# Cross-attention and block-quantised FFN on eight cores: attention from fp32 products in strips of the array, against bf16 high and low parts

## The chip, the cores and the metric

The kernel runs on all 8 NeuronCores of one Trainium2 chip. Every core has 512 of the 4,096 query rows; two cores share a context. Nothing is exchanged between cores. The metric is the device time of the slowest core in microseconds, lower is better. Before the change it is 74.55 us, the median of three runs (73.64 to 75.91).

## What is computed

```python
x = x + attention(layernorm(x), ctx_1024)       # 16 heads of 16, 77 keys, softmax over keys, then @ Wo.T + bo
x = x + ffn(layernorm(x))                       # 256 -> 1024, exact gelu, -> 256
# ffn: lowprec_linear quantises input and weight in blocks of 32 (shared exponent, 3 mantissa bits)
scores = einsum('bhqd,bhkd->bhqk', Q, K) / sqrt(16)
weights = softmax(scores)
attn = einsum('bhqk,bhkd->bhqd', weights, V)
```

All is fp32. The block quantisation rounds, so that small errors of the attention can move a value to another step: hence products of fp32 accuracy.

## The kernel before

One program per core, written by hand: five streams of instructions (`@block.sync`, `gpsimd`, `tensor`, `scalar`, `vector`), each in the order in which it stands in the code, tied by semaphores. A core's 512 tokens are four tiles of 128 (t = 0 to 3) in two halves (u = 0, 1) of 256. Heads come in two groups (g) of 8, since 8 heads of 16 fill 128 partitions.

TensorE first runs `warm()` (L373, nine products of an idle operand, `WARM` on L56), then keys (L384), fp32 transposes of the normalised x (L392), and the query projection `q_project` (L403). Queries and keys are split into a bf16 high part and a low part (`q_hi`, `q_lo`, `kb_hi`, `kb_lo`); `q_minus_high` subtracts the high part in PSUM by a product with the negative identity (L411). `kb_hi` and `kb_lo` hold every head's keys with all other heads' rows at zero, so one product over 128 rows gives two heads x 64 keys, or eight heads x 16 slots for the last 13 keys ("rest").

`max_scores` (L431) makes bf16 scores with tokens on partitions, from which VectorE takes each head's negated maximum (`maxima`, L956); `max_transpose` turns them and ScalarE copies them (`maxT`). `scores(u, n)` has ten units per half: high x high, low x high, high x low (L455 to L457) and a product that subtracts the maximum with a selector of 16 rows (L458). ScalarE takes the exponential of two units at a time (L767), VectorE forms its low part (`p_low`, L951), and `pv(t, f)` (L481 to L483) multiplies: probabilities are stationary, values (2 x 16 columns and two columns of ones for the sums) move. VectorE divides, `attn_transpose` (L494) turns the result, ScalarE copies it, and `wo_project` (L502, L504) projects.

Biases are added by a product of three rows of ones with three bf16 parts of the bias (L502, L548, L592, L609, L616). GpSimd rounds the feed-forward weights (L313, L316) between the roots of the layer norms. The feed-forward part is `ffn1` (L548, L550), gelu, rounding, `hq_transpose` (L584) and `ffn2` (L592 to L596).

Of the kernel before, what the change touches and what calls it, by code (L numbers as in the profile page):

```python
# [34 lines left out]
P = 128  # L35
# [14 lines left out]
UNITS = G * (1 + GH // 2)  # L50
VW = 2 * DH + 2
# [4 lines left out]
WARM = 9  # L56
BF_AT, BO_AT, BP_AT, BV_AT = 0, HID, HID + D, HID + 2 * D
BIAS_ROWS = (HID + 3 * D) // P
MAX_ORDER = [(i, 2 * g + k) for g in range(G) for i in range(2) for k in range(2)]
# [9 lines left out]
assert 0 < REST <= SLOT and GH * SLOT == P and HB * SUB == P  # L69

CTX_COLS = KEYS + P
ID32, RMASK = 0, P
C32 = P + GH + 2
ID16, HMASK, FOLD = 0, P, P + GH
FOLD_AT = P - P // MC
NEG_ID = FOLD + 2 * P - P // MC
C16 = NEG_ID + P


def xattn_ffn(nc, x, ctx, wk, wq, wv, wo, bias, row_bias, w_fc, w_proj, const32, const16, select, out):  # L80
    es = ExitStack()
    with es:
# [6 lines left out]

        c32 = sb("c32", [P, C32])  # L90
        c16 = sb("c16", [P, C16], BF16)
        sel = sb("sel", [H, H * SLOTS], BF16)
        ident, row_mask, parity = c32[:, 0:P], c32[:, RMASK:RMASK + GH], c32[:, RMASK + GH:]
        ident_bf, head_mask, neg_ident = c16[:, 0:P], c16[:, HMASK:HMASK + GH], c16[:, NEG_ID:]
        x_in = sb("x_in", [P, NT, D])
        ctxT = sb("ctxT", [P, KC, CTX_COLS])
        wkT, wqT, wvT, woT = (sb(n, [P, KC, D]) for n in ("wkT", "wqT", "wvT", "woT"))
        b_in = sb("b_in", [P, 2, G])
# [3 lines left out]
        b_rows = sb("b_rows", [3, BIAS_ROWS * P], BF16)  # L102
        ones = sb("ones", [3, P], BF16)
# [3 lines left out]
        k_hi = sb("k_hi", [P, G, KEYS], BF16)  # L107
        k_lo = sb("k_lo", [P, G, KEYS], BF16)
        kb_hi = sb("kb_hi", [P, G, GH * SLOTS], BF16)
        kb_lo = sb("kb_lo", [P, G, GH * SLOTS], BF16)  # L110
        v_main = sb("v_main", [P, PAIRS, VW])
        v_rest = sb("v_rest", [P, G, GH // 2, VW])
        vm_part = [sb(f"vm_part{n}", [P, PAIRS, VW], BF16) for n in range(2)]
        vr_part = [sb(f"vr_part{n}", [P, G, GH // 2, VW], BF16) for n in range(2)]

# [46 lines left out]
        Q0, SC0, MX0, PV0 = 0, 2, 4, 6  # L162
# [3 lines left out]
        ld = {n: sem(f"{n}_loaded") for n in ("x0", "x1", "c32", "c16", "sel", "ctx", "wk", "wq", "wv", "wo", "bias", "bf", "wf0", "wf1", "wp")}  # L166
# [35 lines left out]
        def blocks_of(kb, n):  # L202

            return ((kb[:, n, 0:GH * MAIN].rearrange("p (h k) -> p h k", h=GH), slice(0, MAIN)),
                    (kb[:, n, GH * MAIN:].rearrange("p (h k) -> p h k", h=GH)[:, :, 0:REST], slice(MAIN, KEYS)))

        def max_bank(u, s):

            return MX0 + s % 2 if u else SC0 + s % 4

        def masked(k):
            shape = [P, GH, k.shape[1]]
            return k.unsqueeze(1).to_broadcast(shape), head_mask.unsqueeze(2).to_broadcast(shape)
# [20 lines left out]
        def _(sp):  # L234
            for name, dst, src in (("x0", x_in[:, 0:2, :], x[:, 0:2, :]), ("ctx", ctxT[:, :, :], ctx), ("wk", wkT[:, :, :], wk),
                                   ("x1", x_in[:, 2:4, :], x[:, 2:4, :]), ("wq", wqT[:, :, :], wq), ("wf0", wf_nat[:, 0:HID], w_fc[:, 0:HID]),
                                   ("sel", sel[:, :], select), ("wv", wvT[:, :, :], wv), ("wf1", wf_nat[:, HID:], w_fc[:, HID:]),
                                   ("wo", woT[:, :, :], wo)):
                sp.dma_start(dst, src).then_inc(ld[name], 16)

            sp.wait_ge(s_bpart, 4)
            for n in range(3):
                sp.dma_start(b_rows[n:n + 1, :].rearrange("o (m n) -> o m n", m=BIAS_ROWS), b_part[n][:, :]).then_inc(ld_rows, 16)
# [1026 lines left out]
```

## Time and profile before

| | |
|---|---|
| Three timed runs | 74.55 median (73.64 to 75.91) us |
| Span of the profiled execution, slowest core (core 1) | 73.5 us; the others 70.1 to 71.9 |
| TensorE busy (PE) | 61.6 us, 84%, 472 instructions |
| TensorE weight loads (PEld) | 38.1 us, 52% |
| VectorE busy (DVE) | 52.9 us, 72%, 127 instructions |
| ScalarE busy (ACT) | 36.3 us, 49%, 75 instructions |
| GpSimd busy (POOL) | 39.4 us, 54%, 57 instructions |
| Share of TensorE in the chain that ended last | 69%, DMA 11% |

The span runs from a core's first to its last instruction in one profiled execution. A busy engine is one that executes something; a product's busy time overlaps with that of the next, so the step from start to start tells what a product costs in a dense stretch. One fp32 product appears as two records.

### The profile page before, as it was taken

What the parts mean: (1) busy time and instruction counts of PE and PEld (TensorE: products, weight loads), DVE (VectorE), ACT (ScalarE), POOL (GpSimd) and SP (SyncE); (2) the same over time, 40 slices, a digit from 0 to 9 for tenths busy, and PEclk for the clock granted to TensorE, in tenths of its full rate; (3) what the DMA queues carried; (4) which work ended last, traced back from release to release, by engine and by line L of the source; (5) the groups of instructions that cost most, each with busy time, mean ns of one, the idle gap of its engine ahead of it and who ended that gap; (6) DMA issues with size and microseconds to landing.
All of it is one profiled execution on the core that took longest, in us unless ns stands there. A gap on an engine that the chain in (4) does not pass through costs nothing.

```text
span 73.5 us, 1678 instructions; the slowest of 8 cores (70.1 to 73.5 us)
## 1 busy us (share of the span) xinstructions
PE 61.6 (84%) x472; PEld 38.1 (52%) x472; DVE 52.9 (72%) x127; ACT 36.3 (49%) x75; POOL 39.4 (54%) x57
## 2 busy tenths in 40 slices
PE   0990069799999996999999999999999989997950
PEld 0320066677476752565466567786725313675730
DVE  2000536877979199999938999888779999999130
ACT  4200005125622776126432566787996859886900
POOL 5100222979505599997294995389873264673000
PEclk9999855555899999999999999999999999999999
DMA  0368998930078000000000000000000000002222
GB/s 0 86 127 255 275 213 195 385 142 1 5 210 366 9 0 0 0 0 9 0 9 0 0 0 0 0 0 9 0 0 4 0 0 0 0 9 71 71 71 71
DMA packets 2600, 4.76 MB, mean 65 GB/s; under 512 B 514, under 2 KB 1424, under 8 KB 2464
## 3 DMA queue, kind: packets, MB, share of 16 engines
q1 hardware_dynamic: 2132, 4.46, 20.4%
q10 hardware_dynamic: 460, 0.21, 1.1%
q8 instruction: 4, 0.07, 0.3%
q14 instruction: 4, 0.03, 0.2%
HBM read 4.13 MB, written 0.52 MB: 63 GB/s over the span
## 4 chain that ended last, share of the span: by engine, by line
PE 69%; DMA 11%; issue 6%; DVE 6%; ACT 3%; SPq 1%; DVEq 0%; ACTq 0%
DMA wkT<-wk 11%; PE ps L403 8%; PE ps L504 6%; PE ps L458 5%; PE ps L596 4%; PE ps L431 4%; PE ps L550 4%; PE ps L455 3%; PE ps L584 3%; PE ps L481 3%; PE ps L384 3%; PE ps L456 2%; PE ps L457 2%; PE ps L548 2%; PE ps L517 2%
## 5 line engine op out<-in xcount | busy, mean ns | idle before, releaser
L767 ACT ACTIVATE prob<-ps 128x512 f32<-128x512 f32 x10 | 6.0, 597 | 8.9 <-PE ps L458 8.8
L951 DVE TENSOR_TENSOR p_lo<-prob 128x512 bf16<-128x512 f32 x10 | 10.1, 1026 | 0.0
L956 DVE TENSOR_REDUCE neg_max<-ps 128x4 bf16<-128x308 f32 x16 | 6.8, 468 | 2.5 <-PE ps L431 2.5
L258 POOL TENSOR_TENSOR rstd<-mv,neg_half 128x1 f32<-128x1 f32 (+1 forms) x6 | 3.6, 608 | 9.0 <-DVE mv L941 6.7
L219 POOL TENSOR_TENSOR hq<-hid,h_mag 128x768 bf16<-128x768 f32 (+1 forms) x4 | 5.5, 1372 | 5.4 <-DVE h_mag L924 5.4
L403 PE MATMUL ps<-xnT,wqT 128*128 128x256 f32 x16 | 6.0, 525 | 0.6 <-ACT xnT L745 0.6
L313 POOL TENSOR_TENSOR wf_nat<-wf_nat,w_mag 128x512 f32<-128x512 f32 x4 | 4.6, 1156 | 3.3 <-DVE w_mag L924 3.3
L313 POOL TENSOR_TENSOR wp_nat<-wp_nat,w_mag 128x512 f32<-128x512 f32 x4 | 4.6, 1158 | 2.8 <-DVE w_mag L924 2.8
L458 PE MATMUL ps<-maxT,sel 16*128 16x256 bf16 x20 | 5.6, 278 | 0.0
L384 PE MATMUL ps<-ctxT,wkT 128*128 128x77 f32 x8 | 2.0, 423 | 4.3 <-DMA wkT<-wk 4.3
L788 ACT ACTIVATE hid<-ps 128x512 f32<-128x512 f32 x8 | 4.8, 601 | 1.5 <-PE ps L550 1.4
L455 PE MATMUL ps<-q_hi,kb_hi 128*128 128x256 bf16 x20 | 5.5, 276 | 0.0
L931 DVE BATCH_NORM_STATS2 stats<-x_in 128x6 f32<-128x256 f32 x4 | 1.5, 418 | 5.5 <-DMA x_in<-x 5.5
L457 PE MATMUL ps<-q_hi,kb_lo 128*128 128x256 bf16 x20 | 5.5, 272 | 0.0
L456 PE MATMUL ps<-q_lo,kb_hi 128*128 128x256 bf16 x20 | 5.4, 272 | 0.0
L377 PE MATMUL ps<-idle 128*128 128x512 bf16 x9 | 3.7, 592 | 1.9 <-DVE idle L1087 1.9
L920 DVE TENSOR_REDUCE h_mag<-hid 128x16 f32<-128x512 f32 x8 | 5.2, 675 | 0.0
L751 ACT ACTIVATE k_hi<-ps,b_in 128x77 bf16<-128x77 f32 x2 | 0.7, 326 | 9.3 <-PE ps L384 9.3
L431 PE MATMUL ps<-kb_hi,q_hi 128*128 128x256 bf16 (+1 forms) x32 | 4.4, 246 | 0.9 <-DVE neg_max L956 0.7
L810 ACT ACTIVATE hqT<-ps 128x512 bf16<-128x512 bf16 x8 | 4.7, 596 | 0.9 <-PE ps L584 0.9
L316 POOL TENSOR_TENSOR wf_q<-wf_nat,w_mag 128x512 bf16<-128x512 f32 x4 | 4.7, 1182 | 0.6
L316 POOL TENSOR_TENSOR wp_q<-wp_nat,w_mag 128x512 bf16<-128x512 f32 x4 | 4.7, 1180 | 0.6
(129 smaller groups left out, 172.0 us busy)
## 6 DMA issues: line engine op xcount, KB each, us to landing
wf_nat<-w_fc SPq DMA_DIRECT2D x2, 512.0 KB, 9.7
wp_nat<-w_proj SPq DMA_DIRECT2D x1, 1024.0 KB, 5.1
x_in<-x SPq DMA_DIRECT2D x2, 256.0 KB, 7.5
out<-y SPq DMA_DIRECT2D x4, 128.0 KB, 1.8
wkT<-wk SPq DMA_DIRECT2D x1, 256.0 KB, 7.8
wqT<-wq SPq DMA_DIRECT2D x1, 256.0 KB, 9.2
wvT<-wv SPq DMA_DIRECT2D x1, 256.0 KB, 8.3
woT<-wo SPq DMA_DIRECT2D x1, 256.0 KB, 8.8
```

Source lines behind the costliest of these rows:

```text
L219: return engine.tensor_tensor(hq[:, t, cols].rearrange("p (b k) -> p b k", k=BLK), hid[:, t, cols].rearrange("p (b k) -> p b k", k=BLK), h ...
L313: g.tensor_tensor(w, w, m, ALU.add).then_inc(s_wadd, 1)
L316: g.tensor_tensor(dst, w, m, ALU.subtract).then_inc(s_wq, 1)
L403: i = mm(ps[:, Q0 + n, 0:HALF], wqT[:, k, n * P:(n + 1) * P], xnT[:, k, half(u)], start=(k == 0), stop=(k == KC - 1))
L431: last = mm(dst[:, :, keys], q_hi[:, c // 2, tok(2 * u + i)], k[:, 4 * (c % 2):4 * (c % 2) + 4, :], start=True, stop=True)
L455: mm(dst, kb_hi[:, g, cols], q_hi[:, g, half(u)], start=True, stop=False)
L456: mm(dst, kb_hi[:, g, cols], q_lo[:, g, half(u)], start=False, stop=False)
L457: mm(dst, kb_lo[:, g, cols], q_hi[:, g, half(u)], start=False, stop=False)
L458: i = mm(dst, sel[:, at:at + P], maxT[:, half(u)], start=False, stop=True)
L767: a(prob[:, u, 2 * f:2 * f + 2, :].rearrange("p a n -> p (a n)"), ps[:, SC0 + (5 * u + f) % 2, :], ACT.Exp, scale=DH ** -0.5).then_inc(s_e ...
L951: v.tensor_tensor(p_lo[:, u, units, :], prob[:, u, units, :], p_hi[:, u, units, :], ALU.subtract).then_inc(s_plo, 1)
L956: v.tensor_reduce(neg_max[:, 2 * u + i, 4 * c:4 * c + 4], ps[:, max_bank(u, s), 0:4 * KEYS].rearrange("p (h k) -> p h k", h=4), AX.X, ALU. ...
```

## The change

Attention is computed from fp32 operands. Queries (`q`), keys (`kb`, `kr`), probabilities (`prob`) and values are kept in fp32; the high and low parts, the subtractions on VectorE and `q_minus_high` go. In `kb` only two heads share a strip of 32 rows (`pair_mask`), so score maxima and main scores are products over 32 rows, four strips one after another with outputs in four banks. Probabilities now move, past stationary values and stationary selectors (`sum_main`, `sum_rest`, `spread`): four products write four strips of 32 output partitions. The result comes out with features on partitions, so the four transposes go; the reciprocals of the sums are spread by a selector product, and ScalarE copies the unnormalised result. Ones and bias rows get 128 rows, zero from the fourth on. `WARM` is 20. The constants become one transfer with most selectors built on GpSimd, x comes in three transfers, and the order on all engines is rewritten around it. In the feed-forward part only the bias products and the place of the fold matrix differ.

```diff
-WARM = 9
+WARM = 20
...
-        b_rows = sb("b_rows", [3, BIAS_ROWS * P], BF16)
-        ones = sb("ones", [3, P], BF16)
+        b_rows = sb("b_rows", [P, BIAS_ROWS * P], BF16)
+        ones = sb("ones", [P, P], BF16)
...
-            for name, dst, src in (("x0", x_in[:, 0:2, :], x[:, 0:2, :]), ("ctx", ctxT[:, :, :], ctx), ("wk", wkT[:, :, :], wk),
-                                   ("x1", x_in[:, 2:4, :], x[:, 2:4, :]), ("wq", wqT[:, :, :], wq), ("wf0", wf_nat[:, 0:HID], w_fc[:, 0:HID]),
...
+            for t in range(2):
+                sp.dma_start(x_in[:, t, :], x[:, t, :]).then_inc(ld[f"x{t}"], 16)
+            for name, dst, src in (("wk", wkT[:, :, :], wk), ("wq", wqT[:, :, :], wq), ("x23", x_in[:, 2:4, :], x[:, 2:4, :]),
...
             g.memset(ones[:, :], 1.0).then_inc(s_zero, 1)
+            g.memset(b_rows[:, :].bitcast(F32), 0.0).then_inc(s_zero, 1)
...
+            def max_products(t, parts, bank):
+
+                for g in range(G):
+                    for j in parts:
+                        rows = slice(j * BLK, (j + 1) * BLK)
+                        i = mm(ps[:, bank + j - parts[0], g * 2 * KEYS:(g + 1) * 2 * KEYS], q[rows, g, tok(t)],
+                               kb[rows, g, :, :].rearrange("p k i -> p (k i)"), start=True, stop=True)
+                i.then_inc(s_ms, 1)
...
-                mm(dst, kb_hi[:, g, cols], q_hi[:, g, half(u)], start=True, stop=False)
-                mm(dst, kb_hi[:, g, cols], q_lo[:, g, half(u)], start=False, stop=False)
-                mm(dst, kb_lo[:, g, cols], q_hi[:, g, half(u)], start=False, stop=False)
-                i = mm(dst, sel[:, at:at + P], maxT[:, half(u)], start=False, stop=True)
...
+            def scores_main(u):
...
+                for g in range(G):
+                    cols = slice(g * HALF, (g + 1) * HALF)
+                    for n, (keys, against) in enumerate(((kb[:, g, 0:MAIN, :], q[:, g, half(u)]), (sel_main[:, g, :, :], maxT[:, half(u)]))):
+                        for j in range(GP):
+                            rows = slice(j * BLK, (j + 1) * BLK)
+                            i = mm(ps[:, FILL_BANK[MAIN_FILLS[u][j]], cols], keys.rearrange("p k i -> p (k i)")[rows, :], against[rows, :], start=(n == 0), stop=(n == 1))
...
-                    mm(dst, hi, values[0], start=(n == 0), stop=False, skip_group_check=True)
-                    mm(dst, hi, values[1], start=False, stop=False, skip_group_check=True)
-                    i = mm(dst, lo, values[0], start=False, stop=(j > 0), skip_group_check=True)
...
+                for v in range(WAYS):
+                    mm(ps[:, PV0 + 1, 0:P], sum_rest[:, v, :, :, :, :].rearrange("p j r w i -> p (j r w i)"), way(u, x, v), start=(v == 0), stop=False, skip_group_check=True)
+                for g in range(G):
+                    mm(ps[:, PV0, g * HALF:(g + 1) * HALF], v_rest[:, g, :, :].rearrange("p h d -> p (h d)"), prob[:, x, g, :], start=(g == 0), stop=False, skip_group_check=True)
...
+            def attend_main(u):
+
+                pe.wait_ge(s_exp, exps_to(MAIN_FILLS[u][-1]))
+                for v in range(WAYS):
+                    for j, x in enumerate(MAIN_FILLS[u]):
+                        i = mm(ps[j * BLK:(j + 1) * BLK, PV0 + 1, 0:P], sum_main[:, v, :, :, :].rearrange("p r w i -> p (r w i)"), way(u, x, v),
+                               start=False, stop=(v == WAYS - 1), skip_group_check=True)
+                i.then_inc(s_sum, 1)
+                for g in range(G):
+                    for j, x in enumerate(MAIN_FILLS[u]):
+                        i = mm(ps[j * BLK:(j + 1) * BLK, PV0, g * HALF:(g + 1) * HALF], v_main[:, GP * g + j, :], prob[:, x, g, :],
+                               start=False, stop=True, skip_group_check=True)
+                i.then_inc(s_pv, 1)
```

TensorE's order in the middle of the program. Before, a stretch with two units of scores (L455 to L458) between steps of the maxima (L431):

```order
L431 MATMUL ps<-kb_hi,q_hi 128x4x64
L431 MATMUL ps<-kb_hi,q_hi 128x4x13
L455 MATMUL ps<-q_hi,kb_hi 128x256
L456 MATMUL ps<-q_lo,kb_hi 128x256
L457 MATMUL ps<-q_hi,kb_lo 128x256
L458 MATMUL ps<-maxT,sel 128x256
L455 MATMUL ps<-q_hi,kb_hi 128x256
L456 MATMUL ps<-q_lo,kb_hi 128x256
L457 MATMUL ps<-q_hi,kb_lo 128x256
L458 MATMUL ps<-maxT,sel 128x256
```

In the changed program, from the scores of half 1 to its first output projections (L475 main scores, L517 sums, L522 values, L531 spreading of the reciprocals, L544 and L546 the projection):

```order
L475 MATMUL ps<-q,kb 128x256 x4
L475 MATMUL ps<-maxT,sel_main 128x256 x4
L475 MATMUL ps<-q,kb 128x256 x4
L475 MATMUL ps<-maxT,sel_main 128x256 x4
L517 MATMUL ps<-prob,sum_main 32x128 x16
L522 MATMUL ps<-prob,v_main 32x256 x8
L531 MATMUL ps<-rsum,spread 128x128 x4
L544 MATMUL ps<-b_rows,ones 128x256
L546 MATMUL ps<-woT,attnT 128x256 x2
L544 MATMUL ps<-b_rows,ones 128x256
L546 MATMUL ps<-woT,attnT 128x256 x2
```

Eight main units of a half are now one block, and the projection follows the attention of its half at once. VectorE's start, before (L931 statistics of a pair of x tiles, L917 their normalisation, L1062 and later rows the keys):

```order
L1087 MEMSET idle 128x512
L931 BN_STATS stats<-x_in 128x6 x2
L936 BN_AGGR mv<-stats 128x2 x2
L941 TENSOR_SCALAR mv<-mv 128x2
L917 TENSOR_SCALAR xn<-x_in,mv,rstd 128x256 x2
L1062 SCALAR_TENSOR_TENSOR k_lo<-ps,b_in,k_hi 128x77
L931 BN_STATS stats<-x_in 128x6 x2
```

and in the changed program, where the same two operations are on L915 and L901:

```order
L1063 MEMSET idle 128x512
L915 BN_STATS stats<-x_in 128x6 x2
L920 BN_AGGR mv<-stats 128x2 x2
L925 TENSOR_SCALAR mv<-mv 128x2
L915 BN_STATS stats<-x_in 128x6 x2
L901 TENSOR_SCALAR xn<-x_in,mv,rstd 128x256 x2
```

The statistics of tiles 2 and 3 now stand ahead of the first normalisation. GpSimd's start in the changed program, behind ten memsets and the two casts; the root of the first layer norm is L268 (before, the six memsets were followed by it at once):

```order
L333 COPY sum_main<-row_masks 128x4x2
L334 COPY sum_rest<-row_masks 128x16x2
L335 COPY spread<-ident 128x128
L268 TENSOR_TENSOR rstd<-mv,neg_half 128x2
L319 CAST b_part<-b_f 14x128
```

The three copies stand there four times, once for each of the four ways.

## Rows read from the trace of the kernel before

**Rows 1.** Cores: span and mean granted TensorE clock.
```profile
core 1: 73.5 us, clock 0.930
core 6: 70.1 us, clock 0.951
```

**Rows 2.** Windows of core 1: length, busy time (count) by engine, granted clock, DMA.
```profile
0.00:13.33 13.33, 6.54 (x22) 3.64 (x22) 4.08 (x15) 2.70 (x5) 3.06 (x13) 0.82 0.70 172
13.33:24.04 10.71, 10.54 (x51) 7.43 (x51) 8.97 (x18) 3.45 (x8) 6.85 (x13) 0.74 0.46 173
24.04:53.45 29.41, 28.18 (x288) 18.47 (x288) 25.24 (x57) 17.28 (x33) 22.09 (x26) 1.00 0.01 2
53.45:71.30 17.85, 16.29 (x114) 8.55 (x114) 14.61 (x39) 12.86 (x30) 7.37 (x8) 1.00 0.07 23
```

**Rows 3.** Timeline of core 1, TensorE's start: start, duration us, what [idle before].
```profile
1.87 3.73 PE L377 MATMUL ps<-idle 128*128 128x512 bf16 x9 [1.87 <-DVE idle L1087]
9.89 1.96 PE L384 MATMUL ps<-ctxT,wkT 128*128 128x77 f32 x8 [4.29 <-DMA wkT<-wk]
11.64 1.06 PE L392 MATMUL ps<-c,xn 128*128 128x128 f32 x4
13.33 3.75 PE L403 MATMUL ps<-xnT,wqT 128*128 128x256 f32 x8 [0.63 <-ACT xnT L745]
```

**Rows 4.** Timeline, TensorE: one unit of scores and the next unit's start.
```profile
35.40 0.28 PE L455 MATMUL ps<-q_hi,kb_hi 128*128 128x256 bf16 x1
35.52 0.27 PE L456 MATMUL ps<-q_lo,kb_hi 128*128 128x256 bf16 x1
35.62 0.27 PE L457 MATMUL ps<-q_hi,kb_lo 128*128 128x256 bf16 x1
35.83 0.28 PE L458 MATMUL ps<-maxT,sel 16*128 16x256 bf16 x1
36.04 0.28 PE L455 MATMUL ps<-q_hi,kb_hi 128*128 128x256 bf16 x1
```

**Rows 5.** Timeline, TensorE: pv of tile 1, and a transpose of the result.
```profile
38.13 0.19 PE L481 MATMUL ps<-vm_part,prob 128*128 128x34 bf16 x1
...
39.10 0.27 PE L455 MATMUL ps<-q_hi,kb_hi 128*128 128x256 bf16 x1
...
41.17 0.44 PE L494 MATMUL ps<-c,attn 128*128 128x128 f32 x2
41.45 0.27 PE L455 MATMUL ps<-q_hi,kb_hi 128*128 128x256 bf16 x1
```

**Rows 6.** Timeline, TensorE: three steps of the maxima, then a projection.
```profile
20.81 0.58 PE L431 MATMUL ps<-kb_hi,q_hi 128*128 128x256 bf16 x6
21.22 1.11 PE L403 MATMUL ps<-xnT,wqT 128*128 128x256 f32 x4
```

**Rows 7.** Timeline, TensorE: output projection of tile 0.
```profile
43.34 0.28 PE L502 MATMUL ps<-b_rows,ones 3*128 3x256 bf16 x1
43.55 1.13 PE L504 MATMUL ps<-woT,attnT 128*128 128x256 f32 x4
44.51 0.18 PE L481 MATMUL ps<-vm_part,prob 128*128 128x34 bf16 x1
```

**Rows 8.** Timeline, TensorE: values of the main keys, first pass and second's start.
```profile
22.26 0.24 PE L609 MATMUL ps<-b_rows,ones 3*64 3x128 bf16 x1
22.43 0.65 PE L611 MATMUL ps<-wvT,ctxT 128*64 128x128 f32 x4
23.01 0.24 PE L609 MATMUL ps<-b_rows,ones 3*64 3x128 bf16 x1
```

**Rows 9.** Timeline of core 0, TensorE: keys and first transposes.
```profile
7.57 1.09 PE L384 MATMUL ps<-ctxT,wkT 128*128 128x77 f32 x8 [1.98 <-DMA wkT<-wk]
8.49 0.96 PE L392 MATMUL ps<-c,xn 128*128 128x128 f32 x4
```

**Rows 10.** Groups by line, VectorE: shapes, count, busy us, mean ns, idle before.
```profile
L951 DVE TENSOR_TENSOR p_lo<-prob 128x512 bf16<-128x512 f32 x10 | 10.1, 1026 | 0.0
L956 DVE TENSOR_REDUCE neg_max<-ps 128x4 bf16<-128x308 f32 x16 | 6.8, 468 | 2.5 <-PE ps L431 2.5
```

**Rows 11.** Timeline of core 1: VectorE's and GpSimd's start.
```profile
7.23 0.75 DVE L931 BATCH_NORM_STATS2 stats<-x_in 128x6 f32<-128x256 f32 x2 [5.50 <-DMA x_in<-x]
...
9.58 0.73 DVE L917 TENSOR_SCALAR xn<-x_in,mv,rstd 128x256 f32<-128x256 f32 x2 [0.97 <-POOL rstd L258]
...
10.29 0.20 POOL L305 COPY v_main<-c 128x16 f32<-128x16 f32 x1 [0.82 <-DMA c<-const]
```

More of the change, by code:

```diff
@@ L49 @@
 REST = KEYS - MAIN
-UNITS = G * (1 + GH // 2)
-VW = 2 * DH + 2
+GP = GH // 2
+FILLS = NH * (GP + 1)
+MAIN_FILLS = [[0, 1, 2, 3], [6, 7, 8, 9]]
+REST_FILL = [4, 5]
+EXP_ORDER = [0, 4, 1, 2, 3, 5, 6, 7, 8, 9]
+FILL_BANK = [2, 3, 4, 5, 7, 1, 2, 3, 4, 5]
+WAYS = 2 * G
+VW = 2 * DH
 BLK = 32
@@ L68, with xattn_ffn @@
 POW_BF16 = 2.0 ** (7 - M_BITS)
[L69 to L74, printed above, removed]
+assert 0 < REST <= SLOT and GH * SLOT == P and HB * SUB == P and GP * BLK == P
+CTX_COLS = MAIN + SLOT
+RMASK, HMASK, PMASK, MAX_AT = P, P + GH + 2, P + 2 * GH + 2, P + 2 * GH + 4
+REST_AT = MAX_AT + 2 * G
+BIAS_AT = REST_AT + G * GH
+FOLD16 = BIAS_AT + 4 * G
+C16 = FOLD16 + P // MC
 FOLD_AT = P - P // MC
-NEG_ID = FOLD + 2 * P - P // MC
-C16 = NEG_ID + P
-def xattn_ffn(nc, x, ctx, wk, wq, wv, wo, bias, row_bias, w_fc, w_proj, const32, const16, select, out):
+FOLD_COLS = 2 * P - P // MC
+def xattn_ffn(nc, x, ctx, wk, wq, wv, wo, row_bias, w_fc, w_proj, const, out):
     es = ExitStack()
@@ new lines, in scores_rest @@
+            def scores_rest(u):
+                if u:
+                    pe.wait_ge(s_mTc, 2)
+                    pe.wait_ge(s_mx, 6)
+                else:
+                    pe.wait_ge(s_sel, 2)
+                    pe.wait_ge(s_kr, G)
+                    pe.wait_ge(s_vr, 1)
+                for g in range(G):
+                    dst = ps[:, FILL_BANK[REST_FILL[u]], g * HALF:(g + 1) * HALF]
+                    mm(dst, kr[:, g, :, :].rearrange("p h s -> p (h s)"), q[:, g, half(u)], start=True, stop=False)
+                    i = mm(dst, sel_rest[:, g * GH:(g + 1) * GH, :].rearrange("p h s -> p (h s)"), maxT[:, half(u)], start=False, stop=True)
+                i.then_inc(s_sc, 1)
@@ L497, in wo_project, with spread_reciprocals @@
+            def spread_reciprocals(u):
+                pe.wait_ge(s_rcp, u + 1)
+                for v in range(WAYS):
+                    at = (v % G) * HALF + (v // G) * P
+                    i = mm(ps[:, PV0 + 1, at:at + P], spread[:, v, :, :, :].rearrange("p j i d -> p (j i d)"), rsum[:, u, :], start=True, stop=True)
+                i.then_inc(s_bc, 1)
             def wo_project(t):
@@ L676, in _ @@
-            pv(1, 4)
-            scores(1, 6)
-            scores(1, 7)
-            attn_transpose(0)
-            scores(1, 8)
-            scores(1, 9)
-            pv(2, 0)
-            attn_transpose(1)
+            max_scores_part(2, 1)
+            scores_rest(0)
+            max_scores_part(3, 0)
+            max_scores_part(3, 1)
+            attend_rest(0)
+            max_transpose(1)
+            scores_rest(1)
+            scores_main(1)
+            attend_main(0)
+            spread_reciprocals(0)
@@ L684, in _ @@
             wo_project(0)
-            for f in range(1, 4):
-                pv(2, f)
+            wo_project(1)
+            attend_rest(1)
+            attend_main(1)
             weight_transpose(0, 0)
-            pv(2, 4)
-            wo_project(1)
-            pv(3, 0)
-            pv(3, 1)
-            attn_transpose(2)
-            for f in range(2, 5):
-                pv(3, f)
+            spread_reciprocals(1)
             weight_transpose(0, 1)
             wo_project(2)
-            attn_transpose(3)
+            wo_project(3)
@@ L698, in _ @@
             weight_transpose(1, 0)
-            wo_project(3)
             xq_transpose(0)
```

604 lines of the change are left out of this document (253 added, 351 removed).

## The prediction

> **What bounds the kernel now.** I read the table of cores first, then the busy time by stage, then TensorE's timeline inside the stages, and last the groups of instructions by line. The slowest core spans 73.5 us and the fastest 70.1 [rows 1]; the three timed runs have a median of 74.55, so 1.05 us lie around the span, and I add that at the end. The stages [rows 2] show three different limits. Up to 13.33 us the core waits for inputs: TensorE is busy 6.54 us, of which 3.7 are the nine idle products [rows 3]. From there to 53.45, where the first feed-forward product starts, TensorE is busy 38.7 of 40.1 us, so its work is the time. In the last 17.85 us it is busy 16.29, while VectorE has 14.61 and ScalarE 12.86: still TensorE, with company. In 13.33 to 24.04 its granted clock is 0.74 in the mean, which is 2.8 us of full-clock work lost in 10.7.
>
> So the sum is one of TensorE's time between 13.33 and 53.45, then of the two ends.
>
> **What the change takes out of TensorE.** A unit of scores is four products: three bf16 ones of 256 columns and one with 16 rows. From one unit to the next it is 0.64 us [rows 4]; 20 units are 12.9. The first three follow at 0.11 us, but the 16-row one starts 0.21 after its predecessor and its successor 0.21 after it: each change of the number of rows costs about 0.10. Probabilities times values: units 0 to 7 of one tile take 0.97 (38.13 to 39.10), the last two six products of 0.025, so 1.12 a tile and 4.5 for four [rows 5]. Transposes of the result: 0.28 a tile (41.17 to 41.45), 1.1 in all [rows 5]. Score maxima: three steps in 0.41, 16 steps 2.2 [rows 6]. Four subtractions of the high part at 0.11: 0.4. Together 21.1 us at full clock.
>
> **What it puts in.** An fp32 product of 256 columns: two of them, in four records, take from 43.55 to 44.51, so 0.48 [rows 7]. Of 128 columns: two in 0.58, so 0.29 [rows 8]. Of 77 columns: eight records, which are four products, in 0.92 at full clock, 0.23 each [rows 9]; 154 columns lie between, 0.32. The products that use the whole array can be priced from these: scores of the rest keys 4 x (0.48 + 0.11) = 2.4; attend_rest twice (4 x 0.29 + 2 x 0.48) = 4.2; spreading the reciprocals 8 x 0.29 = 2.3.
>
> The others use a quarter of the array each: 32 score maxima products and 16 main score products on strips of 32 rows, 32 sum and 16 value products on strips of 32 output columns, always four strips in turn (two for the partial maxima). No row here shows two strips at work at once, so bounds stand for them. Low: a group of four costs one product. Maxima 8 x 0.32 = 2.6, main scores 4 x (0.48 + 0.11) = 2.4, attend_main twice (4 x 0.29 + 2 x 0.48) = 4.2. High: each waits for the last. Maxima 32 x 0.32 = 10.2, main scores 16 x 0.59 = 9.4, attend_main 2 x (16 x 0.29 + 8 x 0.48) = 17.0. Between them is the loading of weights: [rows 9] give 0.115 us per record with 128 stationary columns and few moving ones, and a maxima tile has 16 such records, 1.84 us, four tiles 7.4. I take the strips as working together but the loads as partly seen: maxima 3.4, main scores 2.8, attend_main 4.2. Seventeen changes of shape at 0.10 [rows 4] add 1.7. In all 2.4 + 4.2 + 2.3 + 3.4 + 2.8 + 4.2 + 1.7 = 21.0, against 21.1 out: **-0.1**. So I read the new attention as no less work for TensorE than the old; it is VectorE that loses ten subtractions of 10.1 us in total [rows 10].
>
> The Trainium skill (TensorE: Matmul & The Clock Gate, part 3, "Packing small matmuls") measures four row strips with 512 columns at 3.07 times the speed of one after another and three column strips at 2.38 times. By that the three strip terms (36.6 one after another) would be near 12 to 13 us, against the 10.4 taken. No run of this kernel shows it yet.
>
> **The other terms.** Bias products: the operand of ones and the bias rows now have 128 rows, zero below the third, instead of 3. Both neighbours of such a product paid 0.10: 43.34 to 43.55 is 0.21 for a product that should take 0.11 [rows 7]. Four in the output projection give 0.8. Twelve in the feed-forward part give 2.4 of TensorE's time, but there ScalarE and VectorE are close behind [rows 2], so I count 1.6; none, if their chains bind, is the other end. The values of the main keys go from two half-width passes of 0.75 to one of 1.07 and the rest loses a change of shape: -0.6 [rows 8]. The Trainium skill (TensorEngine Tiling, Key Properties) says a change of tiling mode drains the engine; the rows agree at 0.10 a time.
>
> Clock: the twenty idle products would end near 8.3 us, since nine took 3.73 [rows 3], 0.41 each for 512 columns, which is the lower of the clock's two levels (1.2 GHz), and eleven more take half as long each at 2.4 GHz. Of the 2.8 us that the low clock costs I take back half, 1.4; nothing and all 2.8 are the ends. If weights landed before 8.3 the key products would wait behind them, but nothing waits for keys then: the layer norm is later.
>
> Start of the query projection: it is 13.33 now. VectorE gets the first x at 7.23, waits 0.97 for the root on GpSimd, and writes xn at 9.58 [rows 11]. After the change the constants and context move to ScalarE's queue and the x tiles are split, which is earlier; but two things come ahead of the first layer norm. On VectorE the statistics of x tiles 2 and 3 stand before it, and their transfer is the fifth on SP's queue; on GpSimd, three microseconds of memsets, two casts and twelve selector copies (0.20 us for a small copy [rows 11]) stand before the root, and these need the constants. The fifth transfer of the old queue, wq, had landed by 13.33, when its first product ran. I set the gain against the delay: 0, from -2 to +1.5.
>
> New waits: maxima before max_copy before scores, twice (ScalarE must copy, and nothing is queued between for half 1), reciprocals, copy and multiplication before wo_project(0). VectorE's maxima are one instruction of 1,232 values, about 1.3 us by 0.468 for 308 [rows 10], and hold the banks. I count 1.3 us of idle TensorE more; half to twice that is open. Weight rounding on GpSimd starts when VectorE gives magnitudes and its last quarters wait for one behind residual1(0); with a faster attention it ends about when the feed-forward part wants it, and costs nothing at this size of gain.
>
> **Sum.** -0.1 - 0.8 - 1.6 - 0.6 - 1.4 + 0 + 1.3 = -3.2; span 73.5 to 70.3, with 1.05 around it 71.3 us.
>
> **The rivals.** A, slower: strips overlap only in pairs. An fp32 product is two records [rows 3, 9], and both use the same strip. If products start in order, the second record of a strip waits for the first, and only then may the next strip begin: n products take n + 1 records instead of 2n. Maxima (1.84 a tile, 7.4, or 5.8 by columns: 6.4) +3.0, main scores 4 x (5 x 0.24 + 0.2) = 5.6, +2.8, attend_main 2 x (17 x 0.12 + 9 x 0.24) = 8.4, +4.2. With 1.0 of it under waits already counted the span is 79.3, the time 80.3. It decides from about 5 us, more than the sum has. For it: nothing in the old kernel would hide it, since TensorE is the bound. Against it: that the records of one product may be issued side by side is not shown either way. The Trainium skill (same page, "What overlaps and what doesn't") says matmuls start and end strictly in program order, which is what this mechanism needs.
>
> B, slower by far: no overlap at all. Strip terms 36.6 instead of 10.4, time about 97. Against it: the order of every one of these loops, strip innermost, costs nothing only if strips overlap; but that is no measurement.
>
> C, no change: the strips overlap, but the waits and GpSimd's selectors eat it, or the first projection starts 1.5 us later and the clock is low again by then, because TensorE is idle before the transposes as it now is before the keys [rows 3]. Then 1.4 and 1.5 are gone: 74.2.
>
> D, larger gain: loads hidden too, all clock back, feed-forward gain whole: -1.6 - 1.4 - 0.8, 67.5.
>
> **Chances.** My forecast with its neighbourhood 0.45 (own range 69 to 73.5), D 0.08, C 0.12, A 0.27, B 0.08. The range 67.0 to 80.5 leaves out B (0.08) and the dearer part of A (about 0.1). A measurement of this kernel tells about 2% from no change, 1.5 us. Faster 0.52, within 2% 0.13, slower 0.35. Likeliest 71.3.
>
> **What would show it.** The step from the first to the fifth product of main scores and of attend_main: near 0.5 for fp32 with 256 columns is my case, 1.2 is A, 1.9 is B. The maxima of a whole tile: 0.65 to 0.9 for mine, 1.4 to 1.9 for A. Bias products followed after 0.11 instead of 0.21. Granted clock above 0.85 between 13 and 24 us. The first query projection between 11 and 14. No subtraction of 1.03 us on VectorE and its busy time near 42 us. What would make the forecast wrong most easily is the concurrency of fp32 strips.

## The result and the profile after

The changed kernel takes 81.21 us (median of 4 runs, 80.73 to 81.41) against 74.98 for the kernel before on the same chip (4 runs, 73.64 to 75.91). The ratio is 1.0969, interval 1.08 to 1.1137: slower, above the predicted range of 67.0 to 80.5. Some executions have one die at a lower clock and take some per cent longer: medians here are of all runs, a ratio with an interval leaves those executions out, and a1, a2, a4 and c2 below have no ratio, since at most one run of each was free of it.

Cores of the changed kernel, to be read against [rows 1]:

```profile
core 0: 78.9 us, clock 0.913
core 1: 72.7 us, clock 0.996
core 6: 79.8 us, clock 0.914
```

One program on one chip spans 72.7 us on one core and 79.8 on another, and the shortest has the highest clock, the longest the lowest two (0.913 and 0.914). The page's line of busy time and its clock row, slowest core (core 6):

```profile
PE 60.3 (76%) x493; PEld 41.2 (52%) x494; DVE 40.4 (51%) x100; ACT 31.9 (40%) x67; POOL 37.9 (47%) x73
PEclk9999998555999999956999999995599999999999
```

The same stages as [rows 2], cut at the first query projection, at 24.04 and at the first feed-forward product (columns as there):

```profile
0.00:14.83 14.83, 8.30 (x33) 3.92 (x33) 4.93 (x17) 2.38 (x5) 8.85 (x37) 0.95 0.80 189
14.83:24.04 9.21, 9.21 (x57) 7.02 (x57) 3.30 (x4) 2.62 (x6) 1.42 (x5) 0.71 0.37 112
24.04:60.59 36.55, 28.73 (x293) 21.40 (x293) 18.04 (x44) 14.99 (x27) 21.15 (x26) 0.91 0.01 2
60.59:77.00 16.41, 14.06 (x113) 8.85 (x112) 13.71 (x37) 11.94 (x30) 6.47 (x6) 1.00 0.05 17
```

The middle, from the query projection to the feed-forward part, was 40.1 us with 1.4 us of idle TensorE; it is 45.8 us with 7.8 idle. Low clock cost 2.8 us there before; now (1 - 0.71) x 9.21 + (1 - 0.91) x 36.55 = 6.0. Some 0.4 of the 6.0 fell on time in which TensorE idled anyway. The balance against the span before: start +1.5, idle in the middle +6.4, idle in the last stage +1.4 (2.35 against 0.99; the last window of [rows 2] runs 0.57 us past the last product, which ends at 70.73), clock +3.2, together 12.5. The span grew by 6.3, so TensorE's work fell by about 6.2 us, or 5.8 with those 0.4 taken off. The saving in work is there, larger than the 3.1 forecast (-0.1 - 0.8 - 1.6 - 0.6), and waits and clock took it twice over.

TensorE's timeline, where it waits, and the products behind each wait:

```profile
8.42 1.01 PE L406 MATMUL ps<-ctxT,wkT 128*128 128x77 f32 x8
12.48 0.73 PE L414 MATMUL ps<-ident,xn 128*128 128x128 f32 x4 [3.04 <-DVE xn L901]
14.83 3.75 PE L425 MATMUL ps<-xnT,wqT 128*128 128x256 f32 x8 [1.61 <-ACT xnT L753]
...
26.05 0.71 PE L475 MATMUL ps<-q,kb 32*128 32x256 f32 x8 [0.73 <-ACT maxT L767]
...
32.35 0.80 PE L433 MATMUL ps<-kb,q 32*128 32x154 f32 x8 [1.06 <-DVE neg_max L942]
33.08 1.50 PE L508 MATMUL ps<-prob,sum_rest 128*128 128x128 f32 x8
34.37 1.91 PE L510 MATMUL ps<-prob,v_rest 128*128 128x256 f32 x4
...
37.23 0.67 PE L490 MATMUL ps<-q,kr 128*128 128x256 f32 x2 [0.74 <-ACT maxT L767]
...
42.10 1.13 PE L531 MATMUL ps<-rsum,spread 128*128 128x128 f32 x8 [0.38 <-DVE rsum L948]
43.90 0.27 PE L544 MATMUL ps<-b_rows,ones 128*128 128x256 bf16 x1 [0.67 <-DVE attnT L955]
...
54.10 0.29 PE L544 MATMUL ps<-b_rows,ones 128*128 128x256 bf16 x1 [2.50 <-DVE attnT L955]
54.20 1.89 PE L546 MATMUL ps<-woT,attnT 128*128 128x256 f32 x4
...
60.59 0.59 PE L594 MATMUL ps<-wfT,xqT 128*128 128x512 bf16 x2 [1.70 <-POOL xq L355]
```

The keys ran 1.5 us earlier than before, but 4.65 us of waiting follow, and the query projection is the same 3.75 us at 1.2 GHz as in [rows 3]. Twice more the clock falls behind a wait: L510 takes 1.91 us where the second half's takes 1.03, and L546 1.89 where the first half's takes 1.03. Behind the wait of 1.70 it does not fall.

The waits of the middle are the same on all eight cores, within 0.01 us up to the one of 2.50. The clock is not: behind the wait of 1.06 it fell on three cores (0, 5, 6), behind that of 2.50 on five (0, 3, 4, 6, 7), and on core 1 behind neither. With the landing of the loads, that is most of what lies between 72.7 and 79.8 us.

VectorE and ScalarE of the same core, at the two long waits:

```profile
11.27 0.75 DVE L915 BATCH_NORM_STATS2 stats<-x_in 128x6 f32<-128x256 f32 x2 [4.85 <-DMA x_in<-x]
...
53.20 0.42 DVE L904 TENSOR_REDUCE x_mag<-xc 128x8 f32<-128x256 f32 x1 [3.31 <-ACT xc L795]
53.54 0.74 DVE L955 TENSOR_TENSOR attnT<-attended,ps 128x256 f32<-128x256 f32 x2
...
13.58 0.56 ACT L759 ACTIVATE k_rest<-ps,consts 128x13 f32<-128x13 f32 x2 [11.23 <-DVE kb L1049]
14.03 0.65 ACT L753 ACTIVATE xnT<-ps 128x256 f32<-128x256 f32 x2
...
50.39 1.28 ACT L787 ACT_TABLE_LOAD   x1
51.68 1.02 ACT L784 ACTIVATE wfT<-ps 128x1024 bf16<-128x1024 bf16 x1
52.60 0.50 ACT L795 ACTIVATE xc<-x,mv 128x256 f32<-128x256 f32 x1
```

Three orders of queueing show. (1) VectorE has the statistics of tiles 2 and 3 ahead of the first normalisation, and they wait for their load. (2) ScalarE has the rest keys, which wait for VectorE's `kb`, ahead of the copies of the transposed x. (3) VectorE has `ln2_block_max(0)` ahead of `normalise(2)`; it needs `xc`, which stands on ScalarE behind a table load and a weight copy of 1.02 us. On core 1 of the same execution the load of (1) is there at 9.32 instead of 11.27 and the projection runs in 1.97 us at 12.89; that is the core with clock 0.996, and its span is 72.7.

### The profile page after: what moved, and what is told of

It reads as the page before. It is cut to its first block, busy times and chain, and to the rows that moved or that the text cites. A ratio compares the mean times of both kernels' runs of the same rounds, so it can differ in the third digit from the quotient of the medians.

```text
span 79.8 us, 1641 instructions; the slowest of 8 cores (72.7 to 79.8 us)
## 1 busy us (share of the span) xinstructions
PE 60.3 (76%) x493; PEld 41.2 (52%) x494; DVE 40.4 (51%) x100; ACT 31.9 (40%) x67; POOL 37.9 (47%) x73
## 4 chain that ended last, share of the span: by engine, by line
PE 48%; DVE 14%; DMA 10%; issue 10%; ACT 8%; POOL 2%; SPq 2%; DVEq 1%; ACTq 0%; POOLq 0%
DMA x_in<-x 10%; PE ps L425 7%; PE ps L433 6%; PE ps L546 4%; PE ps L475 3%; PE ps L510 3%; PE ps L508 3%; PE ps L490 3%; PE ps L517 3%; PE ps L641 2%; DVE h_mag L904 2%; PE ps L594 2%; DVE xq L1000 2%; DVE hq L227 2%; ACT L787 2%
## 5 line engine op out<-in xcount | busy, mean ns | idle before, releaser
L399 PE MATMUL ps<-idle 128*128 128x512 bf16 x20 | 6.7, 513 | 1.9 <-DVE idle L1063 1.9
L268 POOL TENSOR_TENSOR rstd<-mv,neg_half 128x1 f32<-128x1 f32 (+1 forms) x6 | 3.9, 649 | 6.7 <-DVE mv L925 3.9
L594 PE MATMUL ps<-wfT,xqT 128*128 128x512 bf16 x16 | 4.7, 378 | 1.7 <-POOL xq L355 1.7
L433 PE MATMUL ps<-kb,q 32*128 32x154 f32 x64 | 5.1, 339 | 1.1 <-DVE neg_max L942 1.1
L936 DVE TENSOR_REDUCE neg_max<-ps 128x16 bf16<-128x1232 f32 x2 | 2.9, 1442 | 5.9 <-PE ps L433 5.8
L915 DVE BATCH_NORM_STATS2 stats<-x_in 128x6 f32<-128x256 f32 x4 | 1.6, 422 | 8.1 <-DMA x_in<-x 8.1
L546 PE MATMUL ps<-woT,attnT 128*128 128x256 f32 x16 | 5.7, 497 | 0.0
L399 PEld LDWEIGHTS ps<-idle 128*128 128x128 bf16 x20 | 2.4, 125 | 5.7 <-issue 4.8
L425 PEld LDWEIGHTS ps<-xnT,wqT 128*128 128x128 f32 x16 | 4.0, 260 | 2.7 <-issue 2.0
L433 PEld LDWEIGHTS ps<-kb,q 32*128 32x128 f32 x64 | 3.8, 210 | 2.9 <-issue 2.9
L759 ACT ACTIVATE k_rest<-ps,consts 128x13 f32<-128x13 f32 x2 | 0.5, 273 | 11.2 <-DVE kb L1049 11.2
L948 DVE RECIPROCAL rsum<-ps 128x128 f32<-128x128 f32 x2 | 1.9, 956 | 6.1 <-PE ps L517 6.1
L641 PE MATMUL ps<-wpT,hqT 128*128 128x256 bf16 x32 | 4.6, 273 | 0.0
```

The source lines that it names most:

```text
L399: mm(ps[:, PV0, :], idle[:, 0:P], idle[:, :], start=True, stop=True)
L425: i = mm(ps[:, Q0 + n, 0:HALF], wqT[:, k, n * P:(n + 1) * P], xnT[:, k, half(u)], start=(k == 0), stop=(k == KC - 1))
L433: i = mm(ps[:, bank + j - parts[0], g * 2 * KEYS:(g + 1) * 2 * KEYS], q[rows, g, tok(t)], kb[rows, g, :, :].rearrange("p k i -> p (k i)"), ...
L546: i = mm(dst, attnT[:, n, tok(t)], woT[:, n, :], start=False, stop=(n == G - 1))
L594: i = mm(dst, xqT[:, t, k, :], wfT[:, k, cols], start=False, stop=(k == KC - 1))
L641: i = mm(dst, hqT[:, t, m, :], wpT[:, m, :], start=False, stop=(m == MC - 1))
```

## The experiments

Theory W: the attention products are as cheap as forecast, and the loss is these three queue orders with the low clock behind each. Rival S: the strips do not run together, so that the products in strips are what costs (the expectations call it P). The trace speaks against S already (below), so the first four kernels move instructions only.

**a1_ln_first**, the changed kernel with (1) turned round:

```diff
-            ln1_stats(1)
             ln1(0)
+            ln1_stats(1)
```


> The changed kernel with one swap on VectorE: the first layer norm (ln1(0)) stands ahead of the statistics of x tiles 2 and 3, as in the kernel before. In the changed kernel those statistics waited 4.85 us for the third x transfer with the root ready at 7.6 us. Theory W (the change loses through new waits, not through its products): the two transposes start at about 9.5 instead of 12.5 us, but ScalarE's copies of xn still stand behind rest_keys, which needs key_pairs, which stands behind the same statistics: the first query projection moves from 14.8 to about 13.5, and the time falls by 1 to 1.5 us, to 79.5 to 80.5. Rival P (the products in strips are what costs): nothing but this 1 us can come of any order of VectorE. If VectorE's order alone were the cause, the projection would start at 10.5 and the time be near 77.

79.52 us (77.68 to 79.93); the kernel before, here and in the next three, 75.70 (73.82 to 76.81). The transposes start at 9.46 instead of 12.48, but the projection only at 13.14:

```profile
13.14 3.49 PE L425 MATMUL ps<-xnT,wqT 128*128 128x256 f32 x8 [2.84 <-ACT xnT L753]
```

The wait went over to (2), which hides most of the gain. The median fell by 1.7 us, the lowest time by 3.1 (77.68 against 80.73). Over all eight cores the median start of the projection moved only from 13.15 to 12.84; what changed more is its length, 3.5 to 3.75 us on seven of the eight cores before and on three now.

**a2_ln_and_copy_first**, a1 and ScalarE's order turned round too:

```diff
+            x_copy(0)
+            x_copy(1)
             rest_keys(0)
             rest_keys(1)
-            x_copy(0)
-            x_copy(1)
```


> As a1, and on ScalarE the copies of xn of tiles 0 and 1 stand ahead of the copies of the rest keys. Theory W: the first query projection starts near 10.5 to 11 us instead of 14.8, the gap between keys and transposes shrinks below 1 us, so that the granted clock stays high in part of 10 to 18 us; 3.5 to 5 us less than the changed kernel, 76 to 77.5. Rival P: at most 1 us less.

75.45 us (75.03 to 76.39), 5.8 less than the changed kernel and more than the 3.5 to 5 that I expected. The projection starts 3.9 us earlier on the slowest core, 2.5 by the median of eight cores (10.69), and runs at 2.4 GHz on all eight:

```profile
10.95 1.97 PE L425 MATMUL ps<-xnT,wqT 128*128 128x256 f32 x8 [0.69 <-ACT xnT L753]
```

**a3_normalise_first**, only (3) turned round:

```diff
-            ln2_block_max(0)
             normalise(2)
             normalise(3)
+            ln2_block_max(0)
```


> The changed kernel with one move on VectorE: normalise(2) and normalise(3) stand ahead of ln2_block_max(0), which waits for ScalarE's centred x behind the table load and a weight copy. Theory W: attnT of tile 2 starts at 51 us of the old trace instead of 53.5, TensorE's wait of 2.50 us before the output projection of tile 2 falls under 0.5, and its products there run at the high clock: 2 to 3.5 us less, 77.7 to 79.2. Rival: the feed-forward part then waits for ScalarE or GpSimd instead (round_x behind the last weight quarter), and less than 1 us is left.

78.32 us (77.71 to 78.90), ratio to the kernel before 1.0576 (1.0423 to 1.073), 2.9 less than the changed kernel. Part of that may be the clock of the start, which this edit does not touch: the projection took 1.97 us on six of eight cores here and on one in the changed kernel's trace.

```profile
51.65 0.27 PE L544 MATMUL ps<-b_rows,ones 128*128 128x256 bf16 x1 [0.23 <-DVE attnT L955]
...
55.94 0.27 PE L577 MATMUL ps<-consts,xq 128*128 128x128 bf16 x2 [1.73 <-POOL xq L355]
```

The wait of 2.50 is 0.23; the wait for GpSimd's rounding, 1.70 in the changed kernel, is still 1.73.

**a4_all_three**, all of them.

> All three moves together. Theory W: the gains add, 5.5 to 8 us less than the changed kernel, 73.5 to 75.7, about the kernel before. If they overlap (the freed time is lost at GpSimd's weight rounding or at VectorE's waits in the middle), 76 to 77. Rival P: above 78.

73.80 us (73.24 to 74.67): 7.4 us less than the changed kernel by the medians, 7.5 by the lowest times, and no product is touched. The slowest core's clock is 0.952, low still at 27 to 30 and at 51 to 55 us; two of eight cores show the first of these stretches, six the second.

**b1_filled_waits**, a4 with nine idle products of 512 columns in three waits: two ahead of `scores_main(0)`, behind a wait for the bank that they write, then four and three:

```diff
             max_scores_part(3, 0)
+            idle_products(PV0, 4)
             max_scores_part(3, 1)
             attend_rest(0)
             max_transpose(1)
+            idle_products(Q0 + 1, 3)
             scores_rest(1)
```


> Kernel a4 (three moves) with nine idle products in TensorE's three waits of the middle: two ahead of scores_main(0), four ahead of the last part of the maxima, three ahead of scores_rest(1). Theory K (the waits also cost through the granted clock): in a4 the clock was low from 26.9 to 30 us of its trace, attend_rest(0) took 3.15 us from start to the next product against 1.85 for attend_rest(1), and the transposes behind it ran low too. With the waits filled the clock stays at its upper level from 12 us on, and 1 to 2 us go. Rival: the clock falls all the same, because the fall has another cause than those waits, or the idle products are longer than the waits and delay what follows: no gain or up to 0.5 us lost.

72.37 us (72.16 to 72.55), ratio 0.9693 (0.9575 to 0.9811) to the kernel before, which has 75.11 (74.27 to 75.76) in this group of four. Against a4, measured on another chip, it is 1.4 less by the medians and 1.1 by the lowest times, too little to be sure of the size. The stretch from 15 to 49.31 us has clock 1.00, and no core shows a low stretch at 27 to 30 us. The waits are filled, not removed, so what is gained is the clock's.

**b2_short_warm**, a4 with `WARM = 9` instead of 20.

> Kernel a4 with nine idle products ahead of the first product instead of twenty. If the long warm-up is worth what the prediction took (1.4 us): the keys start near 7.5 instead of 8.6, but the granted clock falls before the query projection, which takes 3.7 instead of 1.9 us; the time rises by 1.5 to 3 us, to 75.3 to 77. If it is worth nothing, within 0.7 us of a4.

76.11 us (75.87 to 76.61), 2.3 more than a4:

```profile
7.71 1.09 PE L406 MATMUL ps<-ctxT,wkT 128*128 128x77 f32 x8 [1.84 <-DMA wkT<-wk]
...
10.94 3.75 PE L425 MATMUL ps<-xnT,wqT 128*128 128x256 f32 x8 [0.62 <-ACT xnT L753]
```

TensorE now idles 1.84 us ahead of the keys, and the projection falls to 1.2 GHz: 3.75 against 1.97, and 3.35 us or more on every core.

**b3_one_strip_at_a_time**, a4 with both pairs of loops of `attend_main` (sums and values) turned inside out, so that one strip's products follow one another:

```diff
-                for v in range(WAYS):
-                    for j, x in enumerate(MAIN_FILLS[u]):
+                for j, x in enumerate(MAIN_FILLS[u]):
+                    for v in range(WAYS):
...
```


> Kernel a4 with the two loops of attend_main in the other order, so that the sum products of one strip of 32 output columns stand one after another (four of them), and the value products of one strip too (two); every product is the same. If fp32 strips work at the same time only when they alternate: the 16 sum products take 3 to 3.9 us instead of 0.90 and the 8 value products 1.9 to 3.8 instead of 0.94, 4 to 11 us for both halves, of which the second half is wholly on the path: time 77 to 83. If strips never overlapped and the products are short for another reason: no change, 73.8.

76.09 us (75.60 to 77.69), 2.3 more than a4. TensorE's sums and values of the second half, first in the changed kernel, then here:

```profile
47.70 1.08 PE L517 MATMUL ps<-prob,sum_main 128*32 128x128 f32 x32
48.60 1.05 PE L522 MATMUL ps<-prob,v_main 128*32 128x256 f32 x16
49.58 0.62 PE L561 MATMUL ps<-consts,wf_q 128*128 128x128 bf16 x8
```
```profile
42.90 2.13 PE L517 MATMUL ps<-prob,sum_main 128*32 128x128 f32 x29
44.77 0.43 PE L522 MATMUL ps<-prob,v_main 128*32 128x256 f32 x3
...
46.16 0.62 PE L561 MATMUL ps<-consts,wf_q 128*128 128x128 bf16 x8
```

In turn, all 32 records of the sums take 0.90 us; strip by strip 29 of them take 1.87, 2.3 times as long a record. The sums gain from neighbours in different strips. The values gain little: from the first sum to the next product behind the values a half takes 3.26 us (42.90 to 46.16) against 1.88 (47.70 to 49.58), and most of the difference is in the sums. Rival S, by which nothing would change, is refuted for these column strips; for the row strips of the scores only the trace speaks (below). I had expected 3 to 3.9 us for the sums and 1.9 to 3.8 for the values, so both came out cheaper, and the total rose by less than the 3 us and more that I expected.

**b4_before_full_bias_rows**, the kernel before with bias rows and ones of 128 rows, zero below the third:

```diff
-ones = sb("ones", [3, P], BF16)
+ones = sb("ones", [P, P], BF16)
-b_rows = sb("b_rows", [3, BIAS_ROWS * P], BF16)
+b_rows = sb("b_rows", [P, BIAS_ROWS * P], BF16)
...
+            g.memset(b_rows[:, :].bitcast(F32), 0.0).then_inc(s_zero, 1)
...
```


> The kernel before with one part of the change alone: ones and bias rows have 128 rows, zero from the fourth on. The prediction's term: 0.8 us in the output projection and 1.6 in the feed-forward part, 2.4 in all, so a ratio of 0.97 to the kernel before. The step from a bias product to the next falls from 0.21 to 0.11 us for 256 columns and from 0.32 to 0.22 for 512. If VectorE's and ScalarE's chains bind the feed-forward part: 0.8 to 1.2 us, ratio 0.985 to 0.99.

72.24 us (71.92 to 72.91), ratio 0.9695 (0.9586 to 0.9803): 2.9 us less by the medians, 2.3 by the ratio. A bias product of 256 columns is followed after 0.11 us instead of 0.21:

```profile
40.21 0.27 PE L504 MATMUL ps<-b_rows,ones 128*128 128x256 bf16 x1
40.32 1.03 PE L506 MATMUL ps<-woT,attnT 128*128 128x256 f32 x4
```

**c1_filled_and_weights_early**, b1 with VectorE's last weight operations ahead of the reciprocal:

```diff
+            weight_block_max(1, 1)
+            weight_scale(1, 1)
+            weight_magnitudes(1, 1)
             reciprocal_sums(0)
-            weight_block_max(1, 1)
             normalise(0)
             normalise(1)
-            weight_scale(1, 1)
...
-            weight_magnitudes(1, 1)
```


> On top of b1_filled_waits, VectorE's last three operations on the second half of the contraction weights (1.16, 0.17 and 0.16 us there) move ahead of the reciprocal of the sums, into 3.42 us in which VectorE waits for TensorE. In b1 GpSimd waits 5.65 us for them (39.52), and so reaches the rounding of tile 0's activations at 48.44, for which TensorE waits 1.72 us; TensorE then runs at the lower clock from 50.5 to 54.3. Theory W (what is left is queueing and the clock that falls behind a wait): GpSimd's wait falls to under 1 us, TensorE's to under 0.3 us, and the low stretch goes: 1.5 to 3 us less than b1's 72.4, so 69.5 to 71. Rival (the end is set by the chain ScalarE centring, VectorE maxima, GpSimd rounding, which does not wait for the weights): under 0.5 us, so 72 to 72.5.

71.65 us (71.31 to 72.19), ratio 0.9537 (0.9458 to 0.9617) to the kernel before, which has 75.09 (73.82 to 76.64) in this group. It is 0.7 us less than b1, where I expected 1.5 to 3, and the two ratios' intervals overlap, so the gain itself is not shown. The slowest core's clock row is full throughout, but TensorE's wait is as long:

```profile
PEclk9999999999999999999999999999999999999999
49.18 0.27 PE L582 MATMUL ps<-consts,xq 128*128 128x128 bf16 x2 [1.70 <-POOL xq L355]
...
40.03 0.56 POOL L268 TENSOR_TENSOR rstd<-mv,neg_half 128x1 f32<-128x1 f32 x1 [1.81 <-DVE mv L980]
...
47.55 0.62 POOL L353 TENSOR_TENSOR xn<-xn,x_mag 128x256 f32<-128x256 f32 x1 [3.85 <-DVE x_mag L917]
```

GpSimd now idles 3.85 us and still gets the magnitudes of tile 0 late: that wait is the chain through ScalarE and VectorE, as the rival had it. The clock behind it goes both ways within one program: it fell at 49 to 53 us on one of eight cores here (core 1) and on three in b1 (4, 6 and 7), behind waits of 1.68 to 1.73 us on every core of both. What decides it stays open.

**c2_before_long_warm**, the kernel before with `WARM = 20`.

> The kernel before with twenty warm-up products instead of nine, nothing else. Its first query projection takes 3.75 us at 1.2 GHz [rows 3]; at 2.4 GHz it took 1.97 in a4_all_three. If the warm-up alone is what keeps the clock, 1.8 us off that step and up to 2.3 in all (the price by b2_short_warm): 72.8 to 73.5, ratio 0.97 to 0.98. If the kernel before loses the clock anyway in its 0.63 and 4.29 us waits, no change: 75.

75.01 us (73.48 to 75.94) against 75.09 (73.82 to 76.64): no gain in the medians, and without a ratio the result is unclear. On the slowest core of the profiled run (core 3):

```profile
11.46 3.15 PE L403 MATMUL ps<-xnT,wqT 128*128 128x256 f32 x8 [2.17 <-DMA wqT<-wq]
```

There TensorE waits for the weights of the projection, and most of the step is at the low clock all the same. That does not explain the whole, since on six of the eight cores the projection took 1.97 us. But on cores 1, 3 and 6 the clock was low again within 57 to 65 us, in the feed-forward part, behind no wait of that part longer than 0.44 us, and the kernel before shows that on no core. Why stays open.

**c3_before_both**, b4 and c2 together.

> The kernel before with the two parts of the change that lie outside attention: bias rows of 128 rows (2.9 us in b4) and twenty warm-up products. If the two add up: 75.1 - 2.9 - 2.0 = 70 to 71, which would be under b1's 72.4 and level with or under c1: then the fp32 attention itself earns nothing over bf16 parts. If it comes out over c1 by 1 us or more, the fp32 strips do earn something once their waits are gone.

71.17 us (71.12 to 71.22), ratio 0.9469 (0.9408 to 0.953). It stands level with c1, the best form of the fp32 attention that I made, whose interval overlaps it. It is 1.1 below b4 by the medians, on another chip, so with the full bias rows the long warm-up does seem to earn something.

**c4_before_stats_first**, the kernel before with order (1) of the changed one.

> The kernel before with the change's order on VectorE at the start: the statistics of tiles 2 and 3, which wait for their own load, stand ahead of the normalising of tiles 0 and 1. Theory W (a wait for a load at the head of VectorE's queue holds the query projection): normalising starts 1.5 to 2.5 us later than 9.58, the projection 1 to 1.5 us later than 13.33 [rows 3], total 0.5 to 2 us more: ratio 1.01 to 1.03. Rival (the load lands before 9.5 us or the projection waits for something else): within 0.3 us.

75.76 us (75.02 to 78.29, 10 runs), ratio 1.0145 (1.0063 to 1.0228). VectorE waits for the load as in the changed kernel:

```profile
10.40 0.75 DVE L931 BATCH_NORM_STATS2 stats<-x_in 128x6 f32<-128x256 f32 x2 [2.57 <-DMA x_in<-x]
11.07 1.39 DVE L917 TENSOR_SCALAR xn<-x_in,mv,rstd 128x256 f32<-128x256 f32 x2
```

and the projection starts at 13.96 instead of 13.33 on the slowest core; by the median of eight cores it is 12.4 instead of 11.2. By the interval this order alone costs the old kernel 0.5 to 1.7 us; in the changed one (2) is stacked on it and there is a clock to lose.

## Why the prediction was wrong

**New waits, +1.3: the step that failed.** Idle TensorE in the middle grew by 6.4 us, and by 1.4 more in the last stage. The waits for the copies of maxima and for reciprocals that I listed are there at about the size I gave (0.73, 0.74, 0.38, 0.67 us). Missing are 2.50 us of order (3), of which a3 leaves 0.23, 1.06 for the maxima (`neg_max`), whose hold on the banks I had named without a size, and 1.70 for GpSimd's rounding, which I had put at nothing and which no run removed. I listed waits along the data and never walked through VectorE's queue around `normalise(2)` to ask what stands ahead of it and what that waits for.

**Start of the projection, 0 (-2 to +1.5).** It came 1.5 us later on the slowest core, at the edge, and 1.9 later by the medians of eight cores (13.15 against 11.23), outside it. I had named the statistics on VectorE but not ScalarE's order (2), and the two work in series: by the medians of the cores a1 alone moves the projection by 0.3 us, a2 by 2.5; the total falls by 1.7 and 5.8.

**Clock, -1.4 (0 to -2.8).** The sign was wrong: it cost 3.2 us more. The range had no loss, since I priced the long warm-up by itself and did not tie the clock to the waits. With the waits at the start mended the warm-up is worth 2.3 us (b2); in the kernel before its worth is unclear (c2). Rival C had the later start and the low clock with it, but only by taking back what the sum had for them (1.4 and 1.5, to 74.2).

**Attention products, -0.1.** Right in mechanism, priced too high. In the changed kernel, from start to start: rest scores 2 x 1.25 (29.24 to 30.49), rest sums and values 2 x 1.85, spreading 2 x 0.96, main scores 2 x 1.30, main sums and values 2 x 1.88; a whole tile of maxima 0.74 at full clock, a part of two strips 0.8, so 2 x 0.74 + 4 x 0.8 = 4.7. Together 19.2 instead of 21.0. What goes was misread too: 38.13 to 39.10 in [rows 5] holds 30 products, the last six of tile 0 and 24 of tile 1, which is as many as a whole tile has. So a tile takes 0.97 and not 1.12, four take 3.9, 20.5 us go instead of 21.1, and the term is -1.3. Of the strip terms only the maxima are dearer than taken (3.4): a half tile in two strips costs as much as a whole in four. The rows of a whole tile of maxima, of a half one, and of the main scores:

```profile
22.41 0.81 PE L433 MATMUL ps<-kb,q 32*128 32x154 f32 x16
23.15 0.28 PE L654 MATMUL ps<-b_rows,ones 128*128 128x256 bf16 x1
...
24.23 0.80 PE L433 MATMUL ps<-kb,q 32*128 32x154 f32 x8
25.04 0.27 PE L460 MATMUL ps<-consts,neg_max 128*128 128x128 bf16 x2
...
39.13 0.61 PE L475 MATMUL ps<-q,kb 32*128 32x256 f32 x8
39.56 0.29 PE L475 MATMUL ps<-maxT,sel_main 32*128 32x256 bf16 x4
```

Four fp32 products of 256 columns, eight records, in 0.43 us (0.54 for the group before it): as much as one product over the whole array (0.48, [rows 7]), where rival A wanted 1.2 and B 1.9. The Trainium skill (TensorE: Matmul & The Clock Gate, part 3, "Packing small matmuls") has 3.07 for four row strips of 512 columns; here four cost about what one costs over the whole array. The two are not the same measure, since no run has the row strips one after another.

**Rival A** gave 80.3 us, near the 81.2 measured, for a reason that the trace refutes: 0.43 us for its 1.2, and 0.74 for a tile of maxima where it wanted 1.4 to 1.9. Its time is no support for it. The program order that it takes from the Trainium skill (TensorE: Matmul & The Clock Gate, part 3, "What overlaps and what doesn't") does not keep products in different strips apart: eight records took 0.43 us.

**Bias products, -0.8 and -1.6.** Mechanism right, and the size fits: b4 has 2.3 us by the ratio, 2.9 by the medians, against 2.4. That spread does not tell whether the feed-forward share, which I had cut to two thirds, comes whole (3.2 in all). That the Trainium skill (TensorEngine Tiling (Array Packing), Key Properties) tells of a drain at a change of mode fits the 0.10 a time that b4 takes away.

**VectorE's busy time** was forecast near 42 and is 40.4. Its maxima of 1,232 values took 1.44 us where I took 1.3.

The span missed the forecast by 9.5 us (79.8 against 70.3). Work came out 3.1 lower than forecast (6.2 against 3.1); start (+1.5), waits (6.4 + 1.4 against 1.3) and clock (+3.2 against -1.4) came out 12.6 higher. The parts that I can price for the work (-1.3 for attention, -3.2 at most for the bias products, -0.6 for the values) make 5.1; the rest, 0.7 to 1.1, I cannot place.

## What to carry to other kernels

When a change rewrites the order on four engines, walk through every queue around each instruction that TensorE waits for: what stands ahead of it, and for whose result that waits. Three such places were worth 7.4 us here, with the clock that came back with them, more than all of the arithmetic. Judge each part against the kernel before by itself: nearly all of what this change is good for was in 128-row bias operands and the warm-up (71.2 us with the old attention), and the fp32 attention with most of its waits mended or filled came to the same time (71.7).

## What I had not expected of the hardware

- Two fp32 strips of a pair took as long as four: 0.80 us for 8 records in two strips, 0.74 for 16 records in four.
- A reciprocal of 128 values a partition took 0.956 us on VectorE, and stood between the sums and the spreading twice.
- A wait can cost more than its length, and does so on some cores only. In b1 nine products that compute nothing, put into waits, gained 1.1 to 1.4 us; the same wait of 1.7 us was followed by low clock on three of eight cores in b1 and on one in c1.
- The clock row does not show all of it: on cores 4 and 7 of the kernel before it is 1.000 throughout the first 70 us, while the projection takes the same 3.75 us there as at 1.2 GHz on core 1.
- The same program differed by 7 us between cores (72.7 to 79.8), with waits of equal length in the middle; the projection started at 12.89 on one and at 14.83 on the other, with a load that landed at 9.3 and 11.3 us, and ran in 1.97 us on the one and 3.75 on the other.
